# A graph attention kernel: edge runs of 30 tiles instead of 35, the segment maxima of all heads on 120 partitions, and the head of the expert stage in groups of five blocks

### Which function is being tuned?

```python
def _gat(x, src, dst, W, a_src, a_dst, b, heads, ch, concat):
    h = (x @ W).reshape(n, heads, ch)
    es = (h * a_src).sum(-1)
    ed = (h * a_dst).sum(-1)
    e = leaky_relu(es[src] + ed[dst], 0.2)
    m = segment_max(e, dst)
    w = exp(e - m[dst])
    alpha = w / segment_sum(w, dst)[dst]
    out = segment_sum(h[src] * alpha[:, :, None], dst)
    ...
# layer 1: 4 heads of 64; layernorm, relu; layer 2: 1 head of 256
xn = layernorm(x)
x = x + gat2(relu(layernorm(gat1(xn)))) + mix(xn)   # mix: attention of rank 4, then a 256-1024-256 gelu MLP
y = layernorm(x)
# experts: top 2 of 8 by gate logits y @ Wg + bg + bias, 256-512-256 relu MLPs
out = x + sum over the two experts of weight * expert(y)
```

### What was edited?

In the edge layers a run has 30 tiles (14 runs, a ring of 60 slots, blocks looked up six at a time). A (tile, head) pair gets a partition of its own: ScalarE copies the scores of a run into a flat tile, one transpose turns it to 120 partitions, and one scan each way, one maximum and two joins cover all heads. The short scan across tiles runs on one partition over all heads. Layer 2 uses the same form, with its one head repeated four times. In the expert stage the sum, the statistics and the normalization go by groups of five blocks, the normalization moves from VectorE to ScalarE, the bias of the second attention layer is added in the mixer, the expert weights are loaded after the rows of x are stored, and the one-hot matrices of the token lists are float16. The diff, cut to its core (the tables that the sort stage makes for the scans also change to 120 partitions and 14 runs):

```diff
 TILES = (EDGES + NT * (P - 1)) // P
 SLOTS = TILES * P
-K = 35
+K = 30
 RUNS = TILES // K
 assert RUNS * K == TILES
-REG = 7
+REG = 6
 assert K % REG == 0
 TR = TILES // 4
 ROWS = 2 * K
+KH = K * HEADS1
+assert KH <= P
...
+                                ps_mark[:, 0:TILES].unsqueeze(2).to_broadcast([P, TILES, HEADS1])).then_inc(S["mark_set"], 1)
 
...
-                        last_ = pe.transpose(ps[0:K, c * P:(c + 1) * P], mark[:, r * K:(r + 1) * K], ident[:])
+                        last_ = pe.matmul(ps[0:KH, c * P:(c + 1) * P], mark_h[:, r * KH:(r + 1) * KH], ident16[:], start=True, stop=True)
                     last_.then_inc(S["runs_turned"], 1)
                 pe.wait_ge(S["last_set"], 1)
                 pe.transpose(ps_small[0:1, 0:TR], filled[:, 4 * P - 1:4 * P], ident[0:TR, 0:TR]).then_inc(S["last_turned"], 1)
...
-                    for h in range(H):
-                        x = ps_x[0:K, h * P:(h + 1) * P]
-                        own.did(dve.tensor_tensor_scan(ahead[:, h, :], k["from_left"][:, c, :], x, -BIG, ALU.min, ALU.max))
-                        own.did(dve.tensor_tensor_scan(back[:, h, ::-1], k["from_right"][:, c, ::-1], x[:, ::-1], -BIG, ALU.min, ALU.max))
+                    x = ps_x[0:KH, 0:P]
+                    own.did(dve.tensor_tensor_scan(ahead[:], k["from_left"][:, c, :], x, -BIG, ALU.min, ALU.max))
+                    own.did(dve.tensor_tensor_scan(back[:, ::-1], k["from_right"][:, c, ::-1], x[:, ::-1], -BIG, ALU.min, ALU.max))
                     own.settle()
                     dve.sem_inc(S["ends_set"], 1)
 
+                def each_head(v):
+                    return v.unsqueeze(1).to_broadcast([1, HEADS1, K])
+
                 def chain(c):
 
-                    now, before = carry[:, c % 2], carry[:, 1 - c % 2]
+                    flat = "o h t -> o (h t)"
+                    own.did(dve.tensor_copy(let_on[:, :, 1:K + 1], each_head(k["pass_left"][:, c, :])))
+                    own.did(dve.tensor_copy(let_back[:], each_head(k["pass_right"][:, c, :])))
+                    if c > 0:
+                        own.did(dve.tensor_copy(ends[:, :, 0], carry[:, :, K]))
                     dve.wait_ge(S["ends_turned"], c + 1)
-                    if c > 0:
-                        link(dve.tensor_copy(now[:, 0:1], before[:, K:K + 1]))
-                    own.did(dve.tensor_tensor_scan(now[:, 1:K + 1], k["pass_left"][0:H, c, :], ps_s[0:H, 0:K], now[:, 0:1], ALU.min, ALU.max))
-                    link(dve.tensor_tensor_scan(carry_back[:, 0:K][:, ::-1], k["pass_right"][0:H, c, ::-1], ps_s[0:H, END_R:END_R + K][:, ::-1],
-                                                -BIG, ALU.min, ALU.max))
-                    link(dve.tensor_tensor(enter[:, 0:K - 1], k["enter_right"][0:H, c, 0:K - 1], carry_back[:, 1:K], ALU.min))
+                    own.did(dve.tensor_copy(ends[:, :, 1:K + 1], ends_l.rearrange("o (t h) -> o h t", h=HEADS1)))
+                    own.did(dve.tensor_copy(ends_back[:], ends_r.rearrange("o (t h) -> o h t", h=HEADS1)))
+                    own.settle()
+                    own.did(dve.tensor_tensor_scan(carry[:].rearrange(flat), let_on[:].rearrange(flat), ends[:].rearrange(flat),
+                                                   -BIG, ALU.min, ALU.max))
+                    link(dve.tensor_tensor_scan(carry_back[:, 0:KH][:, ::-1], let_back[:].rearrange(flat)[:, ::-1],
+                                                ends_back[:].rearrange(flat)[:, ::-1], -BIG, ALU.min, ALU.max))
+                    own.did(dve.tensor_copy(left_in[:].rearrange("o t h -> o h t"), carry[:, :, 0:K]))
+                    link(dve.tensor_tensor(enter[:].rearrange("o t h -> o h t"), each_head(k["enter_right"][:, c, :]),
+                                           carry_back[:, 1:KH + 1].rearrange("o (h t) -> o h t", t=K), ALU.min))
                     dve.sem_inc(S["carry_set"], 1)
 
                 def join(c):
...
                     dve.wait_ge(S["carry_turned"], c + 1)
                     own.settle()
-                    for h in range(H):
-                        own.did(dve.scalar_tensor_tensor(most[:, h, :], k["left_open"][:, c, :], ps_s[0:K, IN_L + h:IN_L + h + 1], most[:, h, :],
-                                                         ALU.min, ALU.max))
-                    own.settle()
-                    for h in range(H):
-                        own.did(dve.scalar_tensor_tensor(most[:, h, :], k["right_open"][:, c, :], ps_s[0:K, IN_R + h:IN_R + h + 1], most[:, h, :],
-                                                         ALU.min, ALU.max))
-                    own.settle()
+                    link(dve.scalar_tensor_tensor(most[:], k["left_open"][:, c, :], in_l, most[:], ALU.min, ALU.max))
+                    link(dve.scalar_tensor_tensor(most[:], k["right_open"][:, c, :], in_r, most[:], ALU.min, ALU.max))
                     dve.sem_inc(S["most_set"], 1)
 
...
 
+                def flatten_x(c):
+
+                    z = c % 2 * K
+                    act.wait_ge(gathered[c % 2], 16 * K * (c // 2 + 1))
+                    if c > 0:
+                        act.wait_ge(S["x_turned"], c)
+                    x = rows[:, z:z + K, C:C + H]
+                    act.activation(x_flat[:].rearrange("p (t h) -> p t h", h=HEADS1), x if wide else x.to_broadcast([P, K, HEADS1]),
+                                   ACT.Copy).then_inc(S["x_set"], 1)
+
                 def message(t):
 
                     if wide and not by_dve(t):
@@ -1130,11 +1157,14 @@
                             msg = rows[:, z, h * (C // H):(h + 1) * (C // H)]
                             last_ = act.activation(msg, msg, ACT.Copy, scale=rows[:, z, C + h:C + h + 1])
                         last_.then_inc(S["act_msg"], 1)
+                flatten_x(0)
                 weigh(0)
                 for c in range(RUNS):
                     for i in range(K):
                         message(c * K + i)
-                        if i == STEP + at_old and c + 1 < RUNS:
+                        if i == (K - 1 if wide else STEP + at_x) and c + 1 < RUNS:
+                            flatten_x(c + 1)
+                        if i == max(STEP + at_old, K - 1 if wide else 0) and c + 1 < RUNS:
                             weigh(c + 1)
                         if mixer:
...
 
-                    z = c % 2 * K
-                    pe.wait_ge(gathered[c % 2], 16 * K * (c // 2 + 1))
+                    pe.wait_ge(S["x_set"], c + 1)
                     if c > 0:
                         pe.wait_ge(S["ends_set"], c)
-                    for h in range(H):
-                        last_ = pe.transpose(ps_x[0:K, h * P:(h + 1) * P], rows[:, z:z + K, C + h], ident[:])
+                    last_ = pe.transpose(ps_x[0:KH, 0:P], x_flat[:], ident[:])
                     last_.then_inc(S["x_turned"], 1)
 
                 def turn_ends(c):
 
                     pe.wait_ge(S["ends_set"], c + 1)
-                    pe.transpose(ps_s[0:H, 0:K], ahead[:, :, P - 1], ident[0:K, 0:K])
-                    pe.transpose(ps_s[0:H, END_R:END_R + K], back[:, :, 0], ident[0:K, 0:K]).then_inc(S["ends_turned"], 1)
+                    pe.transpose(ends_l, ahead[:, P - 1:P], ident[0:KH, 0:KH])
+                    pe.transpose(ends_r, back[:, 0:1], ident[0:KH, 0:KH]).then_inc(S["ends_turned"], 1)
 
                 def turn_carry(c):
 
                     pe.wait_ge(S["carry_set"], c + 1)
-                    pe.transpose(ps_s[0:K, IN_L:IN_L + H], carry[:, c % 2, 0:K], ident[0:H, 0:H])
-                    pe.transpose(ps_s[0:K, IN_R:IN_R + H], enter[:], ident[0:H, 0:H]).then_inc(S["carry_turned"], 1)
+                    flat = "o t h -> o (t h)"
+                    pe.matmul(in_l, left_in[:].rearrange(flat), k["ones"][0:1, 0:1], start=True, stop=True)
+                    pe.matmul(in_r, enter[:].rearrange(flat), k["ones"][0:1, 0:1], start=True, stop=True).then_inc(S["carry_turned"], 1)
 
                 def turn_most(c):
 
                     pe.wait_ge(S["most_set"], c + 1)
                     if c > 0:
                         pe.wait_ge(S["drop_set"], c)
-                    for h in range(H):
-                        last_ = pe.transpose(ps_m[:, h * K:(h + 1) * K], most[:, h, :], ident[0:K, 0:K])
+                    last_ = pe.transpose(ps_m[:, 0:KH], most[:], ident[0:KH, 0:KH])
                     last_.then_inc(S["most_turned"], 1)
 
                 def spread_scale(c):
 
                     if c > 0:
                         pe.wait_ge(S["less_set"], c)
...
-                for gr in range(NT // GROUP):
-                    if gr > 1:
-                        sp.wait_ge(S["used"], gr - 1)
-                    rows = mixed[gr * GROUP * P:(gr + 1) * GROUP * P, :]
-                    sp.dma_start(add[:, gr % 2], rows.rearrange("(t p) c -> p t c", p=P)).then_inc(add_in[gr % 2], 16)
...
+                for g, ts in enumerate(groups):
+                    sp.dma_start(add[:, ts[0]:ts[-1] + 1, :],
```

(117 more changed lines are left out.)

120 lines of the change are left out of this document (62 added, 58 removed).

### Where does the old version spend its time?

One profiled execution on the slowest core, in us unless ns is written; L12 is line 12 of the kernel. 1 busy time (PEld: TensorE's weight loads), 2 busy tenths in 40 slices (PEclk: granted clock), 3 DMA queues, 4 the chain that ended last, 5 costly groups with the idle time before them and its releaser, 6 DMA issues. The chain is left out here.

```text
span 2201.5 us, 29752 instructions
## 1 busy us (share of the span) xinstructions
PE 1597.8 (73%) x8214; PEld 1056.3 (48%) x8214; DVE 1362.4 (62%) x3921; ACT 646.3 (29%) x2134; POOL 1018.3 (46%) x1023
## 2 busy tenths in 40 slices
PE   6578886047777777775357889889788863699996
PEld 6455662024444444443234455566565543666654
DVE  8797779357777777778265655665555565532222
ACT  2224320044466545664200111112111111033332
POOL 3001110577777777700477775565555000055553
PEclk9799997567677766677658898798697875599998
DMA  4212210344444454520646453443345128033332
GB/s 119 73 55 78 97 60 3 114 125 124 126 126 123 126 144 126 121 20 32 199 139 176 134 143 91 120 131 110 109 118 108 21 73 282 3 59 58 52 57 32
DMA packets 112088, 220.49 MB, mean 100 GB/s; under 512 B 30830, under 2 KB 73116, under 8 KB 108732
## 3 DMA queue, kind: packets, MB, share of 16 engines
q0 software_dynamic: 53952, 133.20, 25.1%
q1 hardware_dynamic: 38550, 63.88, 8.9%
q10 hardware_dynamic: 19430, 21.51, 3.0%
HBM read 190.98 MB, written 28.47 MB: 100 GB/s over the span
## 5 line engine op out<-in xcount | busy, mean ns | idle before, releaser
L937 POOL DMA_INDIRECT rows_h<-table,src_col x840 | 828.6, 986 | 568.1 <-POOLq L125 210.5
L1225 PE MATMUL ps_o<-rows_h,to_dst 128*128 128x260 f32 (+1 forms) x1680 | 621.1, 491 | 154.1 <-DVE acc L1081 85.8
L1081 DVE TENSOR_TENSOR acc<-acc,ps_o 128x260 f32 (+1 forms) x840 | 355.4, 423 | 261.6 <-PE ps_o L1225 210.9
L1225 PEld LDWEIGHTS ps_o<-rows_h,to_dst 128*128 128x128 f32 x1680 | 342.8, 233 | 326.2 <-issue 191.5
L1131 ACT ACTIVATE rows_h<-rows_h 128x64 f32<-128x64 f32 x1260 | 301.7, 331 | 0.0
L1063 DVE TENSOR_SCALAR to_dst<-iota_row,dst_col,weight 128x128 f32<-128x128 f32 x420 | 144.2, 356 | 22.6 <-issue 15.5
L1880 POOL DMA_INDIRECT out<-y_out,into_i x56 | 88.4, 1578 | 107.9 <-DVE y_out L2021 94.2
L1057 DVE TENSOR_SCALAR to_dst<-iota_row,dst_col 128x128 f32<-128x128 f32 x420 | 118.4, 293 | 17.5 <-issue 13.9
L1872 POOL DMA_INDIRECT by_run<-routed_rows,from_i x56 | 55.0, 982 | 139.8 <-DVEq L2003 123.0
L2125 PE MATMUL ps_xt<-ffn_w,xgT 128*128 x224 | 108.2, 606 | 0.7 <-ACT xgT L2053 0.7
L2021 DVE TENSOR_SCALAR y_out<-y_sum,by_run 128x256 f32<-128x256 f32 x56 | 20.0, 357 | 140.6 <-DMA out<-y_out,into_i 94.9
(11 more groups left out here) (495 smaller groups left out, 2573.3 us busy)
## 6 DMA issues: line engine op xcount, KB each, us to landing
dst_b<-dst_row SPq DMA_DIRECT2D x24, 1120.0 KB, 6.2
rows_h<-table,src_col POOLq DMA_INDIRECT x840
lo_b<-lo_row SPq DMA_DIRECT2D x20, 640.0 KB, 3.9
ffn_w<-in_L_ffn_W ACTq DMA_DIRECT2D x2, 4096.0 KB, 30.1
mix_xg<-xn_rows ACTq DMA_DIRECT2D x12, 514.0 KB, 5.6
table<-tabrow POOLq DMA_DIRECT2D x25, 130.0 KB, 2.5
table<-tabrow SPq DMA_DIRECT2D x25, 129.0 KB, 2.3
xn_rows<-by_run POOLq DMA_DIRECT2D x5, 642.5 KB, 4.9
```

Source lines behind the costliest of these rows:

```text
L937: pool.indirect_dma_start(rows[:, t % ROWS, :], None, table, bass.IndirectOffsetOnAxis(k["src_col"][:, t:t + 1], 0)).then_inc(gathered[t / ...
L1081: dve.tensor_tensor(at, at, ps_o[t % OUTS][:, 0:W], ALU.add).then_inc(S["added"], 1)
L1225: pe.matmul(ps_o[t % OUTS][:, 0:W], to_dst[:, t % RING, :], rows[:, t % ROWS, :], start=True, stop=True).then_inc(S["summed"], 1)
```

### How fast was the old version?

| stretch, us | what | PE | DVE | ACT | POOL | clock |
|---|---|---|---|---|---|---|
| 0 to 400 | sort, tables | 281 | 330 | 105 | 46 | 0.89 |
| 400 to 1003 | layer 1 | 400 | 426 | 308 | 414 | 0.71 |
| 700 to 800 | of it, middle | 76 | 78 | 59 | 77 (78 gathers) | 0.70 |
| 1050 to 1800 | layer 2 and mixer | 595 | 420 | 115 | 414 | 0.80 |
| 1800 to 1930 | head of the experts | 55 | 70 | 13 | 3 | 0.50 |
| 1930 to 2201 | 56 expert tiles | 243 | 78 | 85 | 140 | 0.96 |

### What was expected?

Stages run one after another, each summed alone, with gathers and run loop close in layer 1 and TensorE the limit in layer 2: -42 - 8 + 6 + 3 = -41, so 2162 us, range 2138 to 2184.

### Did it help?

New time over old: 0.9847, so faster.

The kernel after takes 2170.64 us, the median of four runs (2169.04 to 2172.1); the kernel before took 2203.33 us beside it. The ratio is 0.9847, with a 95% interval of 0.9834 to 0.9859: 33 us off, inside the forecast range of 2138 to 2184.

What follows compares the result with a forecast made beforehand.

Steps and rivals of the forecast that it cites:

- The head: Start of the expert stage: mixer rows first, sums by groups of five, logits near 1847 instead of 1884, lists halved; 42 us off.
- The float16 lists: Token lists in the expert stage: float16 one-hots halve the list phase, 10 us off.
- Layer 1: First edge layer: gathers need 38.5 us a run, run loop about 39; 14 runs take what 12 took, shorter tail; 8 us off.
- Layer 2: Second edge layer: TensorE is the limit, two more preparations cost some 6 us each, first run fills 6 us earlier; 6 us on.
- the earlier fill: Start of layer 2: the first run, now of 30 tiles, fills 6 us earlier.
- The sort: Sort stage before the layers: larger tables and scans add 3 us.
- The strongest way to the other side: Layer 1: ScalarE's flat copy behind the last tile's messages makes 43 us a run, 63 us more, kernel 2225 us; held unlikely.

### Why was the prediction right, and where it was wrong?

The kernel got 33 us faster, 2203.3 to 2170.6, and the forecast was 41 us, 2162. The main cause of the outcome is the new head of the expert stage: put alone on the kernel before, it makes 2155.6 us, a ratio of 0.9782, and its stage goes from 123.0 to 75.6 us. All the rest of the change together costs 15 us more than it brings.

**The head, forecast at 42 us, gave 48.** The mechanism was right: the mixer's rows come first, VectorE hands TensorE the first blocks after one group of five instead of after all 25, and the 25 blocks then run at TensorE's own pace, 30 us in both kernels. I had put the logits 37 us earlier and they came 35 us earlier. I had read the pace of the 25 blocks as 35 us, counted from 1849; TensorE's first transpose started at 1854.1, so it was 30 us before the change too. A group took VectorE 5.1 us where I had 6. With all groups summed before the first is normalized the head takes 13.9 us longer, with the weights loaded early as before 6.2 us. The float16 lists gave 13 us where I had 10. I had said that the list phase halves, and it did, but I had sized it by its list matmuls, 21.6 us; from the first one-hot to the first gather it is 25.6 us, and it came to 12.4. TensorE's list matmuls went from 100 of 420 ns to 50 of 238 and left VectorE to set the pace. The granted clock was 0.50 while TensorE worked on these blocks, before and after, the lower of its two levels, 1.2 GHz; it had stood idle for 15 us or more ahead of them, so the pace of 1.17 us a block is that of the lower level. The 128x1280 one-hots went from 1484 to 820 ns in float16. The Trainium skill ("VectorE: DVE Perf Modes", the perf-mode tier table) has `tensor_tensor` on bf16 SBUF operands at twice the rate of fp32; for float16 the trace nearly agrees in this operation, 1.8 times, and does not in another: the product of 128x560 elements, one of whose operands repeats each value along the last axis, took 734 ns in float32 and 736 in float16. So VectorE's work on the lists fell by 3 us only (7.4 to 4.1 us in the wide one-hots), and most of the gain is TensorE's.

**Layer 1, forecast at 8 us off, gave 11.8, and the scans had next to no part in it.** The mechanism held: the gathers set the pace, 14 runs took what 12 had taken, and the shorter tail behind the last gather gave the gain. One step of the argument failed: that a run of 30 tiles needs six of eight scans gone to keep to 39 us. With runs of 30 and the maxima still done head by head, the first weights of successive runs lie 39.1 us apart and layer 1 took 594.6 us; with two scans a run in place of eight, 39.2 us and 593.0. The scans were not on the path: the 420 gathers, issued back to back, take 539 us in either and took 541 us before. What was gained lies behind the last gather: the last sum came 63.2 us after the start of that gather before, 54.8 us with the shorter runs, 53.0 us with the 120 partitions on top. The shorter runs alone give 8.4 us there, which is the term as forecast.

**Layer 2, forecast at 6 us on, gave 24, and this step failed.** It had two errors. One is size: two more preparations were put at 6 us each, with 6 us back from the earlier fill. With runs of 30 alone the fill did come 6.8 us earlier (53.4 to 46.6 us), but the 420 tiles took 18.2 us more, 9 us for each added run, so the sum was 11.4 us by these profiles. That the two added preparations are the whole of it was not tried alone. The other is a cost I left out: I took the 120 partitions to be free where TensorE is the limit. In layer 2, with one head, the form saves no scan and makes VectorE's chain on one partition 1.7 us long instead of 0.8; TensorE, in order, stood for it 11.4 us in 14 runs, and the layer took 12.5 us more than head by head. Of these, 2.8 us lie ahead of the first sum, in the preparation of the first run (49.4 us instead of 46.6), and 9.7 in the 420 tiles. With one tile more between that chain and the transpose that needs it, the wait fell to 1.9 us, layer 2 to 746.5 us and the kernel to 2159.2 us. How the 24 us divide is not settled: profiles of one and the same layer 2 differ by up to 7 us, and the medians, with all other stages as profiled, would give the shorter runs some 5 us and the form some 18, an estimate. That the form costs time is seen in the medians alone, 2150.1 us with the shorter runs head by head and 2170.6 us with the 120 partitions on top.

**The sort, forecast at 3 us on, gave 6.3.** With the tables of 14 runs on 30 partitions it is 1.6 us, and the form adds 4.7: a copy of the marks for each head, 1.9 us, and at the end TensorE's transposes of the edge columns, for which VectorE waits 5.0 us instead of 2.4.

**The strongest way to the other side did not happen.** It was that ScalarE's flat copy of the scores, standing behind the last message, would stretch each run of layer 1 to 43 us. The first weights of successive runs lie 39.2 us apart on average (459.1 to 968.9 us in 13 steps), close to the gathers' pace of 30 times 1.28 us, 38.5.

The total came 9 us from the forecast because errors of both signs met: 6 us (head) and 4 us (layer 1) of gain forecast too little, and 2 us in the stages put at nothing, against 18 us (layer 2) and 3 us (sort) of cost forecast too little. That it lies so well inside the range is in part luck.

### What carries over to other kernels?

Group a stage so that the next engine can start on the first part: 25 blocks that cost TensorE 30 us either way ended 35 us earlier because they began after one group and not after all. Before batching small operations onto more partitions, find what the stage waits for: in a stage bound by its gathers eight scans or two are the same, and in a stage bound by TensorE a longer chain on another engine, between two of TensorE's instructions, is paid wherever it outlasts the work that stands between them; here one tile more of that work took 9.5 of the 11.4 us of waiting away. And a change of several parts should be timed part by part: here the whole was 15 us slower than its best part.

### What did the hardware show that was not expected?

A small VectorE operation stood still under a GpSimd one. The timeline of the kernel after, at the start of the expert stage (start us, us):

```profile
1820.29 4.19 POOL L1895 IOTA by_run<- 128x1280 f16 x1 [72.07 <-POOLq L127]
```

```profile
1820.52 3.99 DVE L1933 TENSOR_SCALAR rden_r<-acc 128x25 f32<-128x25 f32 x1
```

The same operation took 0.12 us in the kernel before, where GpSimd's iota had 50 columns and was over in 0.21 us. Here it ends 0.03 us after the iota, and it took 3.99 us in the kernel with the new head alone too, which has the same iota. The Trainium skill ("SBUF — State Buffer", in "SBUF: two separate sides") says that VectorE, in its two-port modes, and GpSimd share a pair of SBUF ports that one holds for a whole instruction; the trace agrees in the times, while it does not show the ports. It cost almost nothing, as the mixer's rows still landed 0.2 us after VectorE was ready for them.

A scan on 120 partitions of 128 elements took 0.42 us against 0.39 on 35 partitions, while one over 124 elements on a single partition took 0.40 and one over 30 elements there 0.26. The scans of the sort's tables, 1792 elements long, took 3.87 us on 120 partitions and 3.86 on 30. Length costs, and the number of partitions next to nothing.
